# One more constant product per item, and sums ahead of score products, in a graph-attention edge loop

## The diff under test

Each item gets one more product, of the identity with 248 columns of the constant matrix `bm`, into columns 264 to 511 of the same PSUM bank; nothing reads them. It stands behind the wait for the accumulator and ahead of the waits for the weighted rows and the one-hot matrix. In a step, TensorE now does the due item's sums first, then the terms of the next quad.

```diff
                         if m % NI == 0:
                             pe.wait_ge(exp_ok, i * 2 + (at // NI + 1))
+                        after(pe, added, k1 - 2)
+                        pe.matmul(ps_acc[m % 2][:, PW:512], ident[:, :], bm[:, :, :].rearrange("p t d -> p (t d)")[:, 0:512 - PW], start=True, stop=True)
                         pe.wait_ge(msg_ok, k1)
                         pe.wait_ge(hot_ok, i * (2 * QUADS) + (at // QI + 1))
-
-                        after(pe, added, k1 - 2)
                         for j in range(G):
...
                             for u in range(QI):
+                                at, m = item(w, v, u, -SUM_LAG)
+                                if is_item(i, at):
+                                    sums(i, at, m)
                                 if is_quad(i, at1):
                                     if u == 0:
                                         edge_terms(i, at1, s1)
                                     right_terms(i, at1, s1, u)
                                 if u == 1 and is_quad(i, at2):
                                     turn_e16(i, at2, s2, r2)
-                                at, m = item(w, v, u, -SUM_LAG)
-                                if is_item(i, at):
-                                    sums(i, at, m)
                                 if v == 2 and u == 2 and is_batch(i, w, 2):
```

## The computation

```python
feat_src = (feat @ W_n).reshape(N, H, D)            # N 6250, H 8, D 32
left = jnp.einsum('eht,et->eh', el[src], mask)      # T = 4 terms per head
right = jnp.einsum('eht,et->eh', er[dst], mask)
em_e = jnp.einsum('eht,et->eh', em, mask)
e = (left + right + em_e) / 3.0
e = jnp.where(e > 0, e, NEG_SLOPE * e)
e_exp = jnp.exp(e - jax.ops.segment_max(e, dst, num_segments=N)[dst])
a = e_exp / jax.ops.segment_sum(e_exp, dst, num_segments=N)[dst]
rst = jax.ops.segment_sum(feat_src[src] * a[:, :, None], dst, num_segments=N)
```

## The kernel as it stood

| What | Value |
|---|---|
| Time, median of three | 4503.83 us |
| The profiled execution's own time, and its span | 4504.74 us, 4503.1 us |
| Busy share of the span: PE, DVE, ACT, POOL | 70%, 44%, 36%, 41% |
| Sums' products, L900, whole span | 3328 passes, 1314.6 us, 534 ns each |
| Packets of the instruction queue (q14), 1500 to 2500 us | 48 |
| Items in 1500 to 2500 us (L1181) | 310 |

### Its profile

How to read it: one execution, slowest core, us unless ns; L and a number is a source line. 1 busy time by engine, 2 the same in 40 slices (tenths; PEclk the granted TensorE clock), 3 DMA queues, 4 the chain that set the end, 5 groups by cost and what they waited for, 6 DMA issues and landing times. The chain is left out here.

```text
span 4503.1 us, 67638 instructions
## 1 busy us (share of the span) xinstructions
PE 3163.6 (70%) x12540; PEld 2407.1 (53%) x12541; DVE 2002.1 (44%) x4985; ACT 1601.0 (36%) x3638; POOL 1857.5 (41%) x2066
## 2 busy tenths in 40 slices
PE   3561577777777777777777777776505999999930
PEld 1241465665556666655655666664503777777720
DVE  5711455555555555555555555557521111111122
ACT  2320444445444444444444444444201222222200
POOL 0014355555555555555555555552062000000036
PEclk9865577677776677677777667777557999999975
DMA  7674344444444444444444444455432000110034
GB/s 221 225 274 134 107 132 130 139 130 130 131 131 138 133 132 130 129 130 138 131 131 130 130 136 136 130 121 73 150 113 106 31 31 30 31 31 30 31 90 147
DMA packets 337209, 535.21 MB, mean 119 GB/s; under 512 B 167849, under 2 KB 255967, under 8 KB 327370
## 3 DMA queue, kind: packets, MB, share of 16 engines
q0 software_dynamic: 97776, 309.23, 25.5%
q1 hardware_dynamic: 214238, 202.11, 14.5%
q10 hardware_dynamic: 25036, 22.45, 1.5%
HBM read 432.74 MB, written 100.82 MB: 118 GB/s over the span
## 5 line engine op out<-in xcount | busy, mean ns | idle before, releaser
L857 POOL DMA_INDIRECT rows<-table,idx x1664 | 1573.7, 946 | 1154.7 <-issue 475.3
L900 PE MATMUL ps_acc<-rows,hot 128*128 128x264 f32 x3328 | 1314.6, 534 | 333.3 <-DVE acc L1195 246.7
L900 PEld LDWEIGHTS ps_acc<-rows,hot 128*128 128x128 f32 x3328 | 791.3, 263 | 477.9 <-issue 356.3
L1195 DVE TENSOR_TENSOR acc<-acc,ps_acc 128x264 f32 x832 | 357.1, 429 | 1047.5 <-PE ps_acc L900 424.7
L885 PEld LDWEIGHTS ps_term<-er,hot_t 128*128 128x128 f32 x3328 | 644.4, 257 | 306.2 <-issue 253.0
L885 PE MATMUL ps_term<-er,hot_t 128*128 x3328 | 626.3, 320 | 147.7 <-issue 108.2
L1181 DVE TENSOR_TENSOR rows<-rows,ps_p 128x512 f32<-128x512 f32 x832 | 566.3, 681 | 2.6 <-ACT ps_p L1003 0.5
L992 ACT ACTIVATE hot<-iota_row,neg_rel 128x128 f32<-128x128 f32 x1664 | 546.0, 388 | 9.0 <-PE ps_acc L900 4.9
L1659 PE MATMUL ps_h<-w,acc 128*128 x1680 | 528.7, 457 | 0.6 <-ACT acc L1590 0.6
L967 ACT COPY e_t<-ps_e 128x128 f32<-128x128 f32 x208 | 57.4, 276 | 989.9 <-remote 374.6
L1582 POOL DMA_DIRECT2D slots_y<-acc x105 | 56.7, 540 | 853.6 <-ACT acc L1599 853.6
(11 more groups left out here) (251 smaller groups left out, 3002.5 us busy)
## 6 DMA issues: line engine op xcount, KB each, us to landing
dst_row<-rel_d SPq DMA_DIRECT2D x52, 1024.0 KB
rows<-table,idx POOLq DMA_INDIRECT x1664
rec<-rec_d SPq DMA_DIRECT2D x848, 24.0 KB
rec_d<-acc SPq DMA_DIRECT2D x16, 1050.0 KB
slots_x<-zero_row ACTq DMA_DIRECT2D x24, 640.0 KB
acc<-slots_x SPq DMA_DIRECT2D x105, 128.0 KB, 2.0
slots_y<-acc POOLq DMA_DIRECT2D x105, 128.0 KB, 2.0
acc<-in_edge_attr_dram SPq DMA_DIRECT2D x16, 700.0 KB
```

What stands on the lines that cost most here:

```text
L857: pool.indirect_dma_start(rows[w][:, t, :], None, table, bass.IndirectOffsetOnAxis(ap=idx[w][:, t:t + 1], axis=0)).then_inc(gathered[w * Q ...
L900: last = pe.matmul(ps_acc[m % 2][:, 0:PW], hot[m // QI % 2][:, m % QI * G + j, :], rows[m // NI][:, tile_of(m % NI, j), 0:PW], start=(j == ...
L1195: dve.tensor_tensor(so_far, so_far, ps_acc[m % 2][:, 0:PW].rearrange("p (h d) -> p h d", h=HEADS), ALU.add).then_inc(added, 1)
```

## On the chip

New time over old: 1.0178, so slower.

The changed kernel takes 4581.94 us (median of 8 runs) against 4500.69 us for the kernel before (8 runs): a ratio of 1.0178, 95% interval 1.0165 to 1.0191, so slower by 81 us.

The account below looks back on a forecast made before the run. It took TensorE to set the edge loop's pace, not by its work alone. Product 520, less 230 returned by the clock, plus 50 for stops, less 80 gained, gave +260 us: 4,760 us, range 4,430 to 5,020.

Parts of the forecast that it names:

- Slower, because TensorE paces the loop and the product stands in its order: Edge loop: two added passes per item run in order on the engine setting the pace; +260 us, chance of slower 0.69.
- sets the pace: Edge loop: TensorE is the limit, not by its work alone; busy 767 us of 1,000 at a mean clock of 0.71.
- The price of the product, 520 us at a clock of 0.8: TensorE, 832 items: two passes of 248 columns each cost 415 to 825 us in all, 520 at clock 0.8.
- The half of a sum that it was priced by: TensorE: the added passes equal half of such a sum, 0.50 us per item at full clock, 0.99 at half.
- The return by the clock, 230 us: TensorE's old work: at clock 0.8 in place of 0.71 it shrinks 86 us per 1,000, 230 over the 2,690 us loop.
- Longer stops, 50 us: Loop's stops: they stay, and a fifth more TensorE instructions may lengthen them by some 50 us, if they follow instruction packets.
- TensorE's idle time to lie mostly in such stops: Edge loop: TensorE's 233 idle us per 1,000 come mostly in blocks where the whole core but the gathers rests.
- A gain of 80 us from sums first and from waits that hide the product: Loop step: VectorE and the gathers go on earlier, and short message waits hide the product; 80 us taken off.
- The strongest way to the other side: TensorE: clock near 1.0 between stops returns some 600 us against 415, 80 hidden; 4,280 to 4,450 us; chance of faster 0.27.

## Afterwards

### Why the prediction was right in direction and wrong in size

The main cause of the outcome: the higher granted clock that the product brought gave back about as much of TensorE's time as the product took, and no more, so a small loss was left. Over the profiled span the product added 381.3 us of TensorE's busy time, and TensorE's other work fell from 3163.6 to 2774.6 us, by 389.0, as the mean granted clock in the loop went from 0.72 to 0.86. TensorE's idle time grew by 90.6 us, and the three together make the loss of 81 us (1.78%). With the product alone, in the old order, the kernel took 4595.81 us, no less than with the whole change; with the new order alone it took 4531.4 us. So the product is enough for the loss. In the old order the product added 0.46 us per item and the other work fell by 0.38, while idle time hardly moved (0.78 in place of 0.76); the new order alone moves time from busy to idle. With the product cut to 8 columns the kernel took 4623.62 us at a clock of 0.62: the 248 columns earned the return, and a product without them loses more.

- **Slower, because TensorE paces the loop and the product stands in its order: right direction.** The product alone is slower by 2.03%. But "sets the pace" was read too literally. With half of the sums' columns left out the kernel became only 1.16% faster (4430.92 us against 4480.76), because the clock fell to 0.52. TensorE's busy time per item is 2.45 us before, 2.45 with the change and 2.32 with half the sums' columns. Columns added or taken are mostly answered by the clock.
- **The price of the product, 520 us at a clock of 0.8: not contradicted.** Its passes last 611 us and add 381, for 229.4 us lie under passes of other products, and 520 is between the two. The half of a sum that it was priced by, 0.50 us at full clock, fits: in the timeline after, the sums start 0.52 us behind the product.
- **The return by the clock, 230 us: the term that failed, 389 us measured.** It would be 618 if all the time that two passes share were put down to the product; at either count 230 is too low. The term assumed a clock of 0.8, and the loop ran at 0.86; the same working at 0.86 gives about 360 us. It also scales by a mean that counts time without work (4.5 us at a clock of 1.00 in one stop before). The trace before held a better estimate: half of the sums' passes took over 500 ns, where 386 ns is the pass at full clock. The sums took 1.59 us per item (1092.2 us for 685 items), and four passes at full clock take 1.06 us, a third less; a third of TensorE's 2.45 us per item is 0.82 us, or 680 us over 832 items for the whole way from 0.72 to 1. The clock went half of that way.
- **Longer stops, 50 us, because there are more instructions: not by this path.** The instruction queue moved 145 packets in the kernel before and 145 after, and the stops of over 1.5 us (stretches in which TensorE, VectorE and ScalarE all rest) went from 91 to 101 us in 2,200. With eight further semaphore increments per item on ScalarE it moved 267 packets, the stops took 78 us, and the kernel lost 0.78% (36 us). The four instructions of the 8-column product cost about 2% (4623.62 us against 4531.4 for the order alone). The number of instructions cannot be the main price. The prediction also took TensorE's idle time to lie mostly in such stops; they are 91 us, and it was idle for about 520 us in those 2,200.
- **A gain of 80 us from sums first and from waits that hide the product: none.** The new order alone costs 0.66%: busy time falls by 0.14 us per item and idle time grows by 0.18, with 100.5 us of waits for ScalarE's one-hot matrix in 2,200 us (1.4 before). As for hiding, in the changed kernel 150.3 us of waits for VectorE's add, in the same 2,200 us, stand ahead of the product, and the sums they hold up start one product later. Put ahead of the score terms instead, the product cost 1.16% in place of 2.03%. Longer stops and hiding were together put at 30 us less; TensorE's idle time grew by 91, which made up for part of the return that was missed.
- **The strongest way to the other side, a clock near 1.0: not reached.** The clock held 0.86 and returned 389 us, where that rival had put 600; it expected idle time to fall as well, and idle time rose. Its own terms, 600 and 80 against 415, add up to about 4,240 us, below the 4,280 to 4,450 that it states.

How the clock rose is on record too. It has two levels, 0.50 and 1.00. From 700 to 2900 us the trace has 129 stretches at the lower one before, 1,251 us in all, and 109 after, 618 us in all: the clock fell nearly as often and came back sooner, after 5.7 us in the mean in place of 9.7. With the 8-column product there are 80 such stretches, 1,691 us in all.

The Trainium skill, page "TensorE: Matmul & The Clock Gate", section "HAM oscillation — how this bites in real kernels", says of a matmul loop whose groups are parted by long waits for DMA that the clock is throttled again at each wait and that the cost of coming back is paid every time. This case agrees in part. Before the change, 4.5 us without work (2011.1 to 2015.6 us) are followed by 6.4 us at a clock of 0.50, and behind 31 of the 34 stops of over 1.5 us the clock is at the lower level 2 us after TensorE starts again. But 129 low stretches are far more than 34 stops, and with the 8-column product the clock was low for most of the time with 4 stops left.

Two things stay open. One is why 1.2% is left even where the product precedes the score terms, with idle time per item unchanged (0.77 against 0.76 us): the return there is 0.38 us per item against the 0.42 that the product adds, which states the loss and does not explain it. The other is why the clock fell, to 0.62, with the 8-column product.

### What to carry to other kernels

Where the granted clock is well below 1, do not price an addition to TensorE by its passes alone, nor a saving: bound the return from the pass times at either clock, and set it against the whole. Take lengths from start to start, since the records of neighbouring passes overlap (229.4 of the product's 610.7 us here). In this loop a product that only fills the engine earned back in TensorE's work about what it added (389.0 against 381.3 us) and the kernel still lost 1.78%, so here it was not worth filling idle columns for the clock alone. If one is added, keep it out of the stretch between a wait and the work that the wait holds up: the product cost 2.03% there and 1.16% elsewhere.

### What the runs showed of the hardware that was not expected

- The clock can move against the load as far as to hide it: half the sums' columns took the loop's clock from 0.72 to 0.52, and passes that were not touched grew from 318 to 375 ns.
- In the stop before 2015.6 us of the kernel before, the trace has SyncE's register instructions at about 0.7 us each (727, 699, 698, 715 ns), where the same ones take 4 to 48 ns right behind it. TensorE's semaphore updates for passes that it had started at 2008.92, 2009.51 and 2010.32 us are recorded together at 2015.60 to 2015.73. That points to something other than one engine waiting for another's computing, but it is not shown: of 577 register instructions of SyncE that took over 500 ns from 700 to 2900 us, only 43 lie in a stop of over 1.5 us. What holds the engines was not settled. With the 8-column product 4 such stops were left of 34.
- Eight semaphore increments per item that nobody waits for, on an engine that is idle half of the time, cost 0.78% (0.51 to 1.05). Not all of them are short: 490 of 5,432 held ScalarE for over 500 ns each.
